# One state's product with C on GpSimd, and the skip term at the head of the y accumulation, in a bidirectional Mamba scan

### What does this kernel compute?

```
xin, z = split(x @ in_proj)                    # 512 channels each
xc     = silu(conv4(xin) + conv_b)
dt, B, C = split(xc @ x_proj)                  # 16, 16, 16 columns
delta  = softplus(dt @ dt_w + dt_b);  A = -exp(A_log)
for t:  h = exp(delta_t * A) * h + (delta_t * xc_t) * B_t      # 512 channels x 16 states
        y_t = sum over states of h * C_t
out    = (y + xc * D) * silu(z) @ out_proj
```

### Which lines change?

State 1's product with C is made by GpSimd, right behind its `dbx` of state 3, from a C row that a DMA broadcasts into `c_wide`. The DRAM scratch now takes the 32 rows of B and C. VectorE and TensorE's `widen_c` leave state 1 out, and VectorE's scan of state 3 waits for the GpSimd product. The skip term is no longer added in states 7 and 8. All of it is the first thing in `y_bank`, in state 1 (`begin_y`), after the gate of the chunk before. It opens the accumulation, so `add_state` of state 0 doesn't. In state 2 the x projection of the chunk after next stands behind `widen_c` instead of ahead of it. `set_skip` moves from state 11 to state 7.

```diff
@@ -33,11 +33,12 @@
 NLOW = DT0 + DTR
 
 
-PE_SKIP, PE_LOW = {7: (0, 1), 8: (2, 3)}, 2
+PE_SKIP, PE_LOW = 1, 2
 PE_STEP = {3: (0, 1), 4: (2, 3)}
 PE_OUT = {5: 0, 6: 1}
 PE_VAR = 9
-PE_X = {2: (0,), 7: (1,), 8: (2,), 9: (3,)}
+PE_X_BEHIND_C = 2
+PE_X = {PE_X_BEHIND_C: (0,), 7: (1,), 8: (2,), 9: (3,)}
 PE_CONV = {10: 0, 11: 1, 12: 2, 13: 3}
 PE_Z = {14: (0, 1), 15: (2, 3)}
 
@@ -52,10 +53,11 @@
 ACT_CONV = {11: 0, 12: 1, 13: 2, 14: 3}
 ACT_HALO = 14
 
+POOL_C = 1
 POOL_SUB, POOL_T1 = (6, 14), (8, 10)
 POOL_DELTA, POOL_DU = 11, 12
 POOL_NORM, POOL_FINAL = 13, 15
-POOL_TAPS, POOL_SKIP, POOL_ROWS = 3, 11, 11
+POOL_TAPS, POOL_SKIP, POOL_ROWS = 3, 7, 11
 
 DVE_GATE, DVE_OUT, DVE_ROWS = 1, {6: 0, 7: 1}, 9
 
@@ -193,10 +195,11 @@
         du = sb("du", [P, 2, MC, HALF])
         tmp = sb("tmp", [P, MC, HALF])
         low = sb("low", [NLOW, HALF])
-        b_low, dt_low = low[PARTS[0]:PARTS[0] + DS], low[DT0:]
+        bc_low, dt_low = low[PARTS[0]:PARTS[0] + 2 * DS], low[DT0:]
         rest = slice(0, PARTS[2] + 2 * DS)
         bc_parts = sb("bc_parts", [NLOW, 2, HALF], BF16)
         b_wide = sb("b_wide", [P, SLOTS, HALF])
+        c_wide = sb("c_wide", [P, HALF])
         dbx = sb("dbx", [P, 3, MC, 1 + HALF])
         hs = sb("hs", [P, 2, MC, 1 + HALF])
         hc = sb("hc", [P, 2, MC, HALF])
@@ -209,7 +212,7 @@
 
         fwd_dram = nc.dram_tensor("fwd_scratch", [P, CHUNKS, KC, HALF], F32, kind="Internal").ap()
         res_dram = nc.dram_tensor("res_scratch", [P, KC, TOK], F32, kind="Internal").ap()
-        b_dram = nc.dram_tensor("b_scratch", [2, DS, HALF], F32, kind="Internal").ap()
+        b_dram = nc.dram_tensor("bc_scratch", [2, 2 * DS, HALF], F32, kind="Internal").ap()
 
         bank = lambda name: ctx.enter_context(nc.psum_tensor(name, [P, 512], F32))
 
@@ -229,8 +232,7 @@
 
         CLOSE = VAR = KC + 1
         NW = 11
-        SKIP_AT = max(PE_SKIP)
-        Y, SKIPPED = DS + 1, SKIP_AT + 1
+        Y, SKIPPED = DS + 1, 1
 
         weights_loaded = sem("weights_loaded", 16 * NW)
         w_out_loaded = sem("w_out_loaded", 16)
@@ -268,8 +270,10 @@
         a_ahead = sem("a_ahead", 2)
         scan_done = sem("scan_done", DS * MC)
         dbx_ready = sem("dbx_ready", DS)
-        c_ready = sem("c_ready", DS)
-        cmul_done = sem("cmul_done", DS)
+        c_loaded = sem("c_loaded", 16)
+        c_ready = sem("c_ready", DS - 1)
+        cmul_done = sem("cmul_done", DS - 1)
+        pool_cmul_done = sem("pool_cmul_done", 1)
         y_added = sem("y_added", Y)
         yg_ready = sem("yg_ready", 1)
         carry_saved = sem("carry_saved", DS)
@@ -342,6 +346,9 @@
             ap = ap.rearrange("p (o t) -> p t o", o=NO)
             return ap[:, ::-1, ::-1] if ch.back else ap
 
+        def vector_products(s):
+            return s - 1 if s > POOL_C else s
+
         def dbx_buffer(ch, s):
             return dbx[:, (s + ch.half) % 3]
 
@@ -383,7 +390,7 @@
 
             def store_b(ch):
                 wait_apart(sp, low_kept, ch.g, 1, passed)
-                sp.dma_start(b_dram[ch.half], b_low[:, :]).then_inc(b_stored.sem, 16)
+                sp.dma_start(b_dram[ch.half], bc_low[:, :]).then_inc(b_stored.sem, 16)
 
             def load_b(ch, s):
                 if s == 0:
@@ -391,6 +398,11 @@
                 wait_apart(sp, dbx_ready, ch.g, s - SLOTS + 1, passed)
                 sp.dma_start(b_wide[:, s % SLOTS, :], b_dram[ch.half, s].partition_broadcast(P)
                              ).then_inc(b_loaded[s % SLOTS].sem, 16)
+
+            def load_c(ch):
+                wait_apart(sp, pool_cmul_done, ch.g, 0, passed)
+                sp.dma_start(c_wide[:, :], b_dram[ch.half, DS + POOL_C].partition_broadcast(P)
+                             ).then_inc(c_loaded.sem, 16)
 
             def fwd_part(ch):
                 return fwd_dram.rearrange("p (b h) k n -> p b h k n", h=2)[:, ch.b, ch.nh]
@@ -427,6 +439,8 @@
                 for s in range(DS):
                     if cur.first and s == (SP_OUT if prv is not None else 0):
                         load_w_out(cur)
+                    if s == 0:
+                        load_c(cur)
                     if s + SLOTS < DS:
                         load_b(cur, s + SLOTS)
                     if prv is not None and s == SP_FWD:
@@ -486,6 +500,13 @@
                 nc.gpsimd.tensor_tensor(w_out[:, :, :], w_out[:, :, :],
                                         row_mean[:, :].unsqueeze(2).broadcast_to([P, MC, DM]), ALU.subtract
                                         ).then_inc(w_out_centred.sem, 1)
+
+            def times_c(ch):
+                pool.wait_ge(c_loaded.sem, c_loaded.at(ch.g, 16))
+                pool.wait_ge(scan_done.sem, scan_done.at(ch.g, MC * (POOL_C + 1)))
+                pool.wait_ge(y_added.sem, y_added.at(ch.g, 0))
+                nc.gpsimd.tensor_tensor(hc[:, POOL_C % 2], hs[:, POOL_C % 2, :, 1:], wide(c_wide[:, :]), ALU.mult
+                                        ).then_inc(pool_cmul_done.sem, 1)
 
             def prepare(s, ch):
                 g, half = ch.g, ch.half
@@ -547,6 +568,8 @@
                     pool.wait_ge(scan_done.sem, scan_done.at(g, MC * states))
                     nc.gpsimd.tensor_tensor(dbx_buffer(cur, s)[:, :, 1:], du[:, cur.half], wide(b_wide[:, s % SLOTS, :]), ALU.mult
                                             ).then_inc(dbx_ready.sem, 1)
+                    if s == POOL_C + 2:
+                        times_c(cur)
                     prepare(s, nxt)
                     if prv is not None:
                         close(s, prv)
@@ -572,31 +595,34 @@
             def widen_c(ch, s):
                 if s == 0:
                     pe.wait_ge(split_step.sem, split_step.at(ch.g, 5))
-                pe.wait_ge(cmul_done.sem, cmul_done.at(ch.g, s))
+                if s == POOL_C:
+                    return
+                pe.wait_ge(cmul_done.sem, cmul_done.at(ch.g, vector_products(s)))
                 nc.tensor.matmul(c_bank[:, 0:HALF], pick[:, s:s + 1].broadcast_to([NLOW, P]), bc_parts[:, ch.half, :],
                                  start=True, stop=True).then_inc(c_ready.sem, 1)
 
             def add_state(ch, s):
-                pe.wait_ge(cmul_done.sem, cmul_done.at(ch.g, s + 1))
-                if s == 0:
-                    pe.wait_ge(yg_ready.sem, yg_ready.at(ch.g, 0))
+                if s == POOL_C:
+                    pe.wait_ge(pool_cmul_done.sem, pool_cmul_done.at(ch.g, 1))
+                else:
+                    pe.wait_ge(cmul_done.sem, cmul_done.at(ch.g, vector_products(s + 1)))
                 flat = hc[:, s % 2].rearrange("p m n -> p (m n)")
                 for c in range(0, MC * HALF, 512):
                     last = nc.tensor.matmul(y_bank[:, c:c + 512], ident[:, :], flat[:, c:c + 512],
-                                            start=(s == 0), stop=(s == DS - 1))
+                                            start=False, stop=(s == DS - 1), skip_group_check=True)
                 last.then_inc(y_added.sem, 1)
 
-            def add_skip(ch, ms):
+            def begin_y(ch):
                 pe.wait_ge(skip_set.sem, skip_set.at(ch.stage, 1))
                 pe.wait_ge(xc_ready.sem, xc_ready.at(ch.g, 1))
-                for m in ms:
+                pe.wait_ge(yg_ready.sem, yg_ready.at(ch.g, 0))
+                for m in range(MC):
                     cuts = [m * HALF] + [c for c in range(0, MC * HALF, 512) if m * HALF < c < (m + 1) * HALF] + [(m + 1) * HALF]
                     for c0, c1 in zip(cuts, cuts[1:]):
                         last = nc.tensor.matmul(y_bank[:, c0:c1], skip_diag[:, m, :],
                                                 xc[:, ch.half, m, c0 - m * HALF:c1 - m * HALF],
-                                                start=False, stop=False)
-                if m == MC - 1:
-                    last.then_inc(y_added.sem, 1)
+                                                start=(c0 % 512 == 0), stop=False, skip_group_check=True)
+                last.then_inc(y_added.sem, 1)
 
             def project(dst, m, ch, made):
                 for k in range(KC):
@@ -701,7 +727,8 @@
                     close(s, prv)
                 if nxt is not None:
                     prepare(s, nxt, prv)
-                convolve(s, nn, nxt, prv)
+                if s != PE_X_BEHIND_C or cur is None:
+                    convolve(s, nn, nxt, prv)
                 if s == PE_VAR and prv is not None:
                     close(s, prv)
                 if nxt is not None:
@@ -716,13 +743,15 @@
             def round_(cur, nxt, nn, prv):
                 for s in range(DS):
                     beside(s, cur, nxt, nn, prv)
+                    if s == PE_SKIP:
+                        begin_y(cur)
                     widen_c(cur, s)
+                    if s == PE_X_BEHIND_C:
+                        convolve(s, nn, nxt, prv)
                     if s > 0:
                         add_state(cur, s - 1)
                     elif prv is not None:
```

(12 more changed lines are left out.)

### What did one profiled run look like?

How to read it: one execution, slowest core, us unless ns; L and a number is a source line. 1 busy time by engine, 2 the same in 40 slices (tenths; PEclk the granted TensorE clock), 3 DMA queues, 4 the chain that set the end, 5 groups by cost and what they waited for, 6 DMA issues and landing times. The chain is left out here.

```text
span 12612.7 us, 145914 instructions
## 1 busy us (share of the span) xinstructions
PE 11463.8 (91%) x31766; PEld 5798.5 (46%) x31766; DVE 11305.8 (90%) x11684; ACT 8438.4 (67%) x16134; POOL 9305.9 (74%) x3029
## 2 busy tenths in 40 slices
PE   7999999999999999989999999999999999866888
PEld 3444444444444444444444444444444444444666
DVE  6999999999999999999999999999999999844222
ACT  6777777777777777767777777777777777611222
POOL 5888888888888888888888888888888888700000
PEclk9999999999999999999999999999999999977999
DMA  2111111111111111111111111111111111100000
GB/s 57 44 44 42 50 45 48 48 46 51 42 44 44 51 48 48 45 49 44 43 44 42 51 48 48 48 50 44 42 44 51 48 48 45 43 0 13 6 6 7
DMA packets 407042, 524.54 MB, mean 42 GB/s; under 512 B 85408, under 2 KB 387392, under 8 KB 406224
## 3 DMA queue, kind: packets, MB, share of 16 engines
q1 hardware_dynamic: 406224, 515.88, 13.7%
HBM read 468.51 MB, written 47.21 MB: 41 GB/s over the span
## 5 line engine op out<-in xcount | busy, mean ns | idle before, releaser
L548 POOL TENSOR_TENSOR dbx<-du,b_wide 128x1536 f32<-128x1536 f32 x2048 | 7053.5, 3452 | 1589.0 <-DVE hs L1005 1587.6
L1005 DVE TENSOR_TENSOR_SCAN hs<-a_bank,dbx 128x384 f32<-128x384 f32 (+1 forms) x7936 | 6968.2, 935 | 127.2 <-ACT a_bank L896 104.7
L896 ACT ACTIVATE a_bank<-delta,decay 128x384 f32<-128x384 f32 x7936 | 4486.7, 582 | 2582.6 <-DVE hs L1005 2562.4
L585 PE MATMUL y_bank<-hc,ident 128*128 128x512 f32 x12288 | 5862.5, 614 | 0.0
L953 DVE TENSOR_TENSOR hc<-hs,c_bank 128x1536 f32<-128x1536 f32 x2048 | 3539.7, 1728 | 98.4 <-PE c_bank L576 96.0
L585 PEld LDWEIGHTS y_bank<-hc,ident 128*128 128x128 f32 x12288 | 2356.9, 197 | 2408.4 <-issue 2407.1
L605 PE MATMUL prep_bank<-X,w_in 128*128 128x384 f32 x4144 | 1468.8, 488 | 18.3 <-DMA w_low<-in_L_conv_x_proj 14.8
L576 PE MATMUL c_bank<-bc_parts,pick 112*128 112x384 bf16 x2048 | 693.4, 339 | 634.3 <-DVE hc L953 628.9
L641 PE MATMUL prep_bank<-xin,tap_diag 128*128 128x384 f32 x3120 | 1118.2, 494 | 106.2 <-ACT prep_bank L787 99.1
L605 PEld LDWEIGHTS prep_bank<-X,w_in 128*128 128x128 f32 x4144 | 789.2, 191 | 628.5 <-issue 186.6
L641 PEld LDWEIGHTS prep_bank<-xin,tap_diag 128*128 128x128 f32 x3120 | 571.3, 189 | 718.5 <-ACT prep_bank L787 267.2
(11 more groups left out here) (162 smaller groups left out, 9724.0 us busy)
## 6 DMA issues: line engine op xcount, KB each, us to landing
b_wide<-b_scratch SPq DMA_DIRECT2D x2052, 192.0 KB, 2.9
fwd_scratch<-fo SPq DMA_DIRECT2D x64, 384.0 KB, 2.5
fwd_in<-fwd_scratch SPq DMA_DIRECT2D x64, 384.0 KB, 3.4
res_scratch<-fo SPq DMA_DIRECT2D x32, 384.0 KB, 2.9
res_in<-res_scratch SPq DMA_DIRECT2D x32, 384.0 KB, 3.9
w_in<-in_L_conv_in_proj SPq DMA_DIRECT2D x9, 1024.0 KB, 5.7
raw_tokens<-in_x SPq DMA_DIRECT2D x48, 128.0 KB, 2.1
out_tokens<-acc SPq DMA_DIRECT2D x16, 384.0 KB, 2.5
```

What stands on the lines that cost most here:

```text
L548: nc.gpsimd.tensor_tensor(dbx_buffer(cur, s)[:, :, 1:], du[:, cur.half], wide(b_wide[:, s % SLOTS, :]), ALU.mult).then_inc(dbx_ready.sem, 1)
L585: last = nc.tensor.matmul(y_bank[:, c:c + 512], ident[:, :], flat[:, c:c + 512], start=(s == 0), stop=(s == DS - 1))
L896: return nc.scalar.activation(decay_bank(n)[:, 1:1 + HALF], delta[:, ch.half, c, :], ACT.Exp, scale=decay[:, ch.back, c, s:s + 1])
L1005: nc.vector.tensor_tensor_scan(hs[:, s % 2, c, first:], decay_bank(n)[:, first:1 + HALF], dbx_buffer(cur, s)[:, c, first:], 0.0, ALU.mult, ...
```

### What were the times without the change?

| what | before |
|---|---|
| median of 3 runs, us | 12623.26 (12616.81 to 12623.57) |
| the profiled execution's own time, us | 12614.58 |
| its span, us | 12612.7 |
| TensorE matmul busy | 11463.8 us, 91% |
| VectorE busy | 11305.8 us, 90% |
| GpSimd busy | 9305.9 us, 74% |
| ScalarE busy | 8438.4 us, 67% |
| product with C, VectorE (L953) | 2048 of 1728 ns |
| scans, VectorE (L1005) | 7936 of 935 ns |
| dbx, GpSimd (L548) | 2048 of 3452 ns |
| identity additions, TensorE (L585) | 12288 of 614 ns |
| C row spread over partitions, TensorE (L576) | 2048 of 339 ns |

### What did the forecast say?

VectorE sets the pace, but TensorE's path at the round's start decides: of 1.74 us freed per round near 0.55 stays, 70 us in all, less 15 us for clock falls, giving 12568 us, range 12450 to 12690.

### Faster or slower?

Run time stayed within half a per cent, down by 0.31%.

The changed kernel takes 12578.5 us (median of 8 runs, 12574.63 to 12582.77) against 12622.06 us before (8 runs, 12614.47 to 12623.77). The ratio is 0.9969 with a 95% interval of 0.996 to 0.9978: 44 us, 0.3%, faster.

A forecast was written before the change was run, and what follows sets the result against it.

The forecast's parts named there:

- main reason: TensorE's path at the round's start decides; nearly all of VectorE's freed 1.74 us per round becomes a wait for ScalarE's decay.
- end it about when state 3's first scan wants the buffer: GpSimd's extra pass of some 3.45 us starts after state 1's last scan; no lasting wait expected there.
- a wait for the decay behind the x projection: VectorE at the round's start: nearly all of the 1.74 us lost; near 0.55 us per round stays, 70 us in all.
- 12.2 us after the gate at full clock: Gate to ScalarE's decay: skip 3.1, addition 2.74, low projection 2.74, C 0.4, x projection 1.5, then 1.7 us.
- took off 15 us: TensorE at the round's start: deduction for rounds whose clock still falls, since 2.1 us of idle time remain.
- The way to the other side: Skip matmuls at half clock in 40% of rounds, 3.4 us each: 174 us against 70, 12727 us; slower by over 0.2%: 0.20.

### Why was the prediction right, and where it erred?

The forecast was 12568 us with a range of 12450 to 12690, and 12578.5 was measured. Its direction, size and main reason held. Two of its terms were wrong by some 100 us each and offset each other, so that the number came so near is in part luck.

The main cause of the small gain is TensorE's path at the start of the round. It leads from VectorE's gate (the instruction that reads `y_bank` of the chunk before and frees it) through the skip term, the addition of state 0, the low projection, C and the x projection to ScalarE's decays. VectorE waited for C and for decays 109 us before and 259 us after in the 9900 us of scan rounds that were looked at, against 200 us of products taken away there. Two losses on that path were shown one by one: with TensorE's idle time ahead of the skip term filled by needless matmuls the kernel took 12451.1 us instead of 12578.5, with ScalarE's copies of state 3 moved behind two more decays 12463.8 us, with both 12388.8 us.

- It said that GpSimd would take the product and end it about when state 3's first scan wants the buffer, without a lasting wait. That held: VectorE has no wait for this product, and its wait for GpSimd's `dbx` is 14.3 us after and 13.9 before. The product took 3.17 us, not 3.45, and ended 0.12 to 0.19 us ahead of that scan. A product much longer would have been waited for.
- It said that nearly all of the freed 1.73 us per round would turn into a wait for the decay behind the x projection. The wait for decays rose from 19.3 to 147.1 us, that for C from 89.3 to 112.2 us, together 151 us of the 200. That is three quarters, not nearly all. When ScalarE's copies in state 3 were moved behind two more decays, the wait for decays fell to 18 us and the kernel gained 115 us. Some 50 us of these are an estimate for falls of the clock that went with it (43 rounds with one instead of 73); with the idle time filled the same move gained 62 us.
- It summed that path to 12.2 us after the gate at full clock, and 11.4 us was measured. In a round of the changed kernel without a fall, start to start, the skip term takes 2.67 us (5903.49 to 5906.16), the addition 2.58, the low projection 2.58 and C 0.17. The sum had 3.1, 2.74, 2.74 and 0.4. Part of this is that whole rows were added: a row of a group of matmuls includes the end of the last one, which overlaps the next group, 0.16 us at each step. The rest is that the skip term was estimated at 3.1 us where its row says 2.84, and C at 0.4 where its row says 0.33. Against this, 0.15 us between the gate's end and the skip term were left out, and ScalarE's part took 1.8 us instead of 1.7. In all the path was summed 0.8 us too long, some 100 us over 128 rounds.
- It took off 15 us for rounds in which the clock still falls, as if these would be few. The idle time did shrink, from 3.8 to 2.2 us, and the time at the lower clock halved, from 604 to 294 us. But 73 of 116 rounds still have a fall, and each delays the scan behind the path by 1.7 us (13.1 against 11.4 us after the gate). With that idle time filled by needless matmuls no round had one, and the kernel took 12451.1 us: 127 us, not 15. The Trainium skill, page "TensorE: Matmul & The Clock Gate", section "What's actually happening", says that the throttled state is the default and activity releases it. The trace agrees: twelve more matmuls per round keep the clock at 1.00 where it was 0.51.
- The way to the other side that it named, a fall in 40% of the rounds at 3.4 us each, had the share too low and the price too high. Measured were 63% and 1.7 us. That costs 0.63 x 1.7 x 128 = 137 us. It did not turn the sign, because the path itself was 0.8 us shorter than in the sum. The kernel before paid for the clock too: it gained 75 us when its own idle time was filled in part.

Neither part has the whole gain of 44 us. With GpSimd's product alone (the skip term back in states 7 and 8) the kernel took 12590.6 us against 12618.9 before, with the skip term at the head alone (the product back on VectorE) 12612.1, which is no clear difference. Both kept the x projection behind C. The first shortens VectorE's work where TensorE's path decides, the second puts 2.8 us of matmuls onto that path and shortens the idle time that fells the clock.

What stays open is why the falls keep to the backward rounds (13 of 14 inner rounds against 4 of 14 in forward ones), with the same idle time of 2.2 us. The gain follows them: the mean inner forward round became 0.75 us shorter (56 of 56 rounds with a fall before, 16 after), the mean backward one did not become shorter (43 of 56 before, 52 after). The later copies brought the number of falls from 73 to 43 with the idle time unchanged. They moved the work of ScalarE and VectorE and shortened the round, and no run separated the length of a round from the rest.

### What carries over to other kernels?

Work taken off the busiest engine is worth only what the next path leaves of it: write down when each input of that engine comes in the stretch where the work goes, start to start, and look for side work (here three copies) that stands ahead of the next input in an engine's order. The Trainium skill, page "TensorE: Matmul & The Clock Gate", section "HAM oscillation — how this bites in real kernels", describes a loop that pays for a fallen clock in each iteration; here too it was paid in most rounds (73 of 116). In this kernel an idle time of 2.2 us ahead of the path that decides was worth filling with needless matmuls (127 us). Before moving matmuls to the place behind such an idle time, ask for the clock that they will run at.

### What was not expected of the hardware?

- An idle time of 2.2 us was enough for the granted clock to fall in 73 of 116 rounds, with TensorE otherwise busy 93% of the time (9215 of 9900 us). In the others, with the same idle time, it stayed at 1.00. After 3.8 us it fell in 98 of 115.
- The same pass of GpSimd over 128x1536 values took 3172 ns as hs times the C row and 3450 ns as du times the B row.
